# Two residual 3x3 convolutions on 16 images: loads one by one, small products between units, another order of GpSimd and VectorE

### What does this kernel compute?

```python
def _L0_conv_ref(x, w_experts, bias, fc_w, fc_b):
    pooled = x.mean(axis=(2, 3))
    routing = jax.nn.softmax(pooled @ fc_w.T + fc_b, axis=1)
    kernels = jnp.einsum('bn,noihw->boihw', routing, w_experts)
    xp = jnp.pad(x, ((0, 0), (0, 0), (1, 1), (1, 1)), mode='reflect')
    ...                      # 3x3 conv of each image with its own kernel
    return out + bias[None, :, None, None]

def _L1_conv_ref(x, weight_int8, scale_weight, bias):
    n = 2.0 ** (ACTBIT - 1) - 1.0
    scale_input = jnp.max(jnp.abs(x_cl)) / 2.0 ** (ACTBIT - 1)
    x_q = jnp.round(jnp.clip(x_cl / scale_input, -n, n))
    acc = lax.conv_general_dilated(x_q, w_hwio, window_strides=(1, 1), padding=((1, 1), (1, 1)), ...)
    out = acc * (scale_input * scale_weight) + bias
...
x = x + _L0_conv_ref(_gn(x), ...)     # _gn: group norm, 8 groups of 2 channels
x = x + _L1_conv_ref(_gn(x), ...)
```

### What does the change do?

Four things. SyncE issues each load as soon as its own place is copied, between the two stores of a pair, where both loads of a pair waited for both copies. TensorE has the product for the group means ahead of the last pair of an image and the mean sums ahead of the first pair of the next, and waits for a pair's two copies one at a time. GpSimd computes the window sums ahead of the first copy of the next image, and copies the first two chunks of an image in four pieces each. VectorE takes statistics, maxima and the small steps in another order from the image's last two pairs on.

```diff
--- before.py
+++ after.py
@@ -277,28 +277,36 @@
                                                  y[rows, 1, (1 - h) * HALF:(2 - h) * HALF]).then_inc(mid_out[1], 16)
 
                 def image(b, odd, left):
-                    for d in range(KC // 2):
+                    def refill(c):
+
+                        if left > 0 or c < KC:
+                            sp.wait_ge(staged, b * KC + c + 1)
+                        if left == 0 or (left == 1 and c >= KC):
+
+                            if c >= KC:
+                                sp.wait_ge(mid_out[c % 2], SENT[c % 2] * (KC // 2 + 1))
+                            if left == 1 or c < KC:
+                                sp.dma_start(xs[:, c % KC, 0:CW], mid_chunks[c % KC]).then_inc(first_in, 16)
+                        elif c < KC - LEAD:
+                            load_x(b + 1, c + LEAD, 1 - odd)
+                        elif c < KC:
+                            if left > 1:
+                                load_x(b + 2, c - (KC - LEAD), odd)
+                        else:
+                            load_x(b + 2, c - KC + LEAD, odd)
+
+                    for d in range(KC // 2 - 1):
+                        refill(2 * d + 2)
                         store(b, d, 0)
-
-                        if left > 0 or d < KC // 2 - 1:
-                            sp.wait_ge(staged, b * KC + 2 * (d + 2))
-                        for c in (2 * d + 2, 2 * d + 3):
-                            if left == 0 or (left == 1 and c >= KC):
-
-                                if c % KC < 2 and c >= KC:
-                                    sp.wait_ge(mid_out[c % 2], SENT[c % 2] * (KC // 2 + 1))
-                                if left == 1 or c < KC:
-                                    sp.dma_start(xs[:, c % KC, 0:CW], mid_chunks[c % KC]).then_inc(first_in, 16)
-                            elif c < KC - LEAD:
-                                load_x(b + 1, c + LEAD, 1 - odd)
-                            elif c < KC:
-                                if left > 1:
-                                    load_x(b + 2, c - (KC - LEAD), odd)
-                            else:
-                                load_x(b + 2, c - KC + LEAD, odd)
-                        if d == KC // 2 - 1 and left > 0:
-                            load_ends(b + 1)
+                        refill(2 * d + 3)
                         store(b, d, 1)
+
+                    store(b, KC // 2 - 1, 0)
+                    refill(KC)
+                    refill(KC + 1)
+                    if left > 0:
+                        load_ends(b + 1)
+                    store(b, KC // 2 - 1, 1)
 
                 with sp.Fori(0, B // 2 - 1) as g:
                     image(2 * g, 0, 2)
@@ -385,8 +393,15 @@
                 def stage_chunk(b, c, odd):
 
                     pool.wait_ge(conv_done, (b * (KC // 2) + c // 2) * PAIR + (BEGUN - PAIR))
-                    copied = nc.gpsimd.tensor_tensor(stage[:, c % PLACES, :], xs[:, slot_of(c, odd), :], one.to_broadcast([P, G * WP]),
-                                                     ALU.mult)
+                    if c < 2:
+
+                        for a in range(G):
+                            copied = nc.gpsimd.tensor_tensor(stage[:, c % PLACES, a * WP:(a + 1) * WP],
+                                                             xs[:, slot_of(c, odd), a * WP:(a + 1) * WP], one.to_broadcast([P, WP]),
+                                                             ALU.mult)
+                    else:
+                        copied = nc.gpsimd.tensor_tensor(stage[:, c % PLACES, :], xs[:, slot_of(c, odd), :],
+                                                         one.to_broadcast([P, G * WP]), ALU.mult)
                     if c > 0:
                         copied.then_inc(staged, 1)
                         return
@@ -431,8 +446,8 @@
                                 stage_chunk(b, c, odd)
                             stage_below(b, d + 1, odd)
                         elif left > 0:
+                            window_sums(b + 1, 1 - odd)
                             stage_chunk(b + 1, 0, 1 - odd)
-                            window_sums(b + 1, 1 - odd)
                             stage_chunk(b + 1, 1, 1 - odd)
                             stage_below(b + 1, 0, 1 - odd)
                         if left > 0 and d < KC // 2 - 1:
@@ -574,7 +589,6 @@
 
                 pe.wait_ge(consts_in, 16 * 4)
                 group_means(0)
-                mean_sums(0)
 
                 def pair_of_chunks(b, j, e, more):
 
@@ -582,9 +596,15 @@
                     d = b * (KC // 2) + 2 * j + e
 
 
+                    pe.wait_ge(y_done, n + (AHEAD - 1))
+                    if e == 0:
+                        with pe.If(j == 0):
+                            mean_sums(b)
+                    elif more:
+                        with pe.If(j == KC // 4 - 1):
+                            group_means(b + 1)
                     pe.wait_ge(even_weights, b + 1)
-                    pe.wait_ge(staged, n + 2)
-                    pe.wait_ge(y_done, n + (AHEAD - 1))
+                    pe.wait_ge(staged, n + 1)
                     settled()
                     evens(e, 0)
                     if e == 0:
@@ -595,6 +615,7 @@
                     elif more:
                         with pe.If(j == KC // 4 - 1):
                             pe.wait_ge(var_ready, b + 2)
+                    pe.wait_ge(staged, n + 2)
                     settled()
                     evens(e, 1)
 
@@ -604,13 +625,6 @@
                     pe.wait_ge(y_done, n + AHEAD)
                     settled()
                     odds(e, 0)
-                    if more:
-                        with pe.If(j == KC // 4 - 1):
-                            pe.wait_ge(y_done, n + (AHEAD + 1))
-                            if e == 0:
-                                group_means(b + 1)
-                            else:
-                                mean_sums(b + 1)
 
                     pe.wait_ge(firsts_done, 16 * d + 16)
                     settled()
@@ -824,37 +838,39 @@
 
                 def image(b, odd, left):
                     n = b * KC
-                    for d in range(KC // 2):
-                        last = d == KC // 2 - 2
-                        if d and not last:
+                    for d in range(KC // 2 - 2):
+                        if d:
                             greatest(n + 2 * d - 1)
-                        if left > 0 and d < KC // 2 - 1:
-                            if last:
-                                base = image_base(b + 1)
-                                early_means(b + 1, 1 - odd, base)
+                        if left > 0:
                             for i in (2 * d + 2, 2 * d + 3):
                                 statistics(b + 1, i, 1 - odd)
-                        if last:
-                            if left > 0:
-                                late_means(b + 1, 1 - odd, base)
-                            greatest(n + 2 * d - 1)
-                            if left > 0:
-                                variance(b + 1, base)
                         greatest(n + 2 * d)
-                        if last and left > 0:
-                            totals(b + 1, 1 - odd, base)
-                            logits(b + 1, base)
-                            routing(b + 1, 1 - odd, base)
-                            switch_even(b + 1)
-                    if left > 0:
-                        mean_of_y(b + 1, base)
-                        switch_odd(b + 1)
+                    if left == 0:
+                        for k in range(KC - 5, KC):
+                            greatest(n + k)
+                        return
+                    base = image_base(b + 1)
+                    early_means(b + 1, 1 - odd, base)
+                    statistics(b + 1, KC - 2, 1 - odd)
+                    greatest(n + KC - 5)
+                    statistics(b + 1, KC - 1, 1 - odd)
+                    late_means(b + 1, 1 - odd, base)
+                    greatest(n + KC - 4)
+                    totals(b + 1, 1 - odd, base)
+                    variance(b + 1, base)
+                    logits(b + 1, base)
+                    routing(b + 1, 1 - odd, base)
+                    switch_even(b + 1)
+                    greatest(n + KC - 3)
+                    mean_of_y(b + 1, base)
+                    switch_odd(b + 1)
+                    greatest(n + KC - 2)
+                    biases(b + 1, 1 - odd, base)
                     if left > 1:
-                        for i in range(LEAD):
-                            statistics(b + 2, i, odd)
-                    if left > 0:
-                        biases(b + 1, 1 - odd, base)
+                        statistics(b + 2, 0, odd)
                     greatest(n + KC - 1)
+                    if left > 1:
+                        statistics(b + 2, 1, odd)
 
                 with dve.Fori(0, B // 2 - 1) as g:
                     image(2 * g, 0, 2)
```

### What does the profiler show before the change?

One profiled execution on the slowest core, in us unless ns is written; L12 is line 12 of the kernel. 1 busy time (PEld: TensorE's weight loads), 2 busy tenths in 40 slices (PEclk: granted clock), 3 DMA queues, 4 the chain that ended last, 5 costly groups with the idle time before them and its releaser, 6 DMA issues.

```text
span 3245.1 us, 111618 instructions
## 1 busy us (share of the span) xinstructions
PE 2762.8 (85%) x46278; PEld 1101.6 (34%) x46406; DVE 2623.1 (81%) x2855; ACT 1580.8 (49%) x1057; POOL 1189.9 (37%) x854
## 2 busy tenths in 40 slices
PE   1998998899889989988999688888888878888887
PEld 0333333333333333333333233332322222232222
DVE  7777777777877777778775399998888888888888
ACT  0555665556555656655565544443333333333332
POOL 2766666667666666766666300000000000000000
PEclk9999999999999999999999899999999999999999
DMA  7988998999889889988998759999999999999998
GB/s 284 311 292 291 314 316 292 304 315 303 296 301 328 293 289 313 318 293 300 313 316 267 251 241 418 426 419 377 382 384 379 380 382 384 380 381 387 380 384 330
DMA packets 194153, 1079.70 MB, mean 333 GB/s; under 512 B 29280, under 2 KB 29280, under 8 KB 95744
## 3 DMA queue, kind: packets, MB, share of 16 engines
q1 hardware_dynamic: 194048, 1078.73, 91.4%
HBM read 541.74 MB, written 536.87 MB: 332 GB/s over the span
## 4 chain that ended last, share of the span: by engine, by line
PE 41%; DMA 23%; DVE 18%; issue 11%; ACT 4%; SPq 2%; DVEq 1%; POOL 1%; ACTq 0%; POOLq 0%
PE acc L552 19%; DMA xs<-mid 18%; PE acc L534 14%; DMA xs<-in_x 6%; PE acc L657 5%; DVE xs L918 4%; DVE bn L700 4%; DVE y L903 3%; ACT y L500 3%; DVE maxs L792 2%; PE acc L672 2%; PE acc L662 1%; DVE ballots L749 1%; ACT y L464 1%; SPq L265 1%
## 5 line engine op out<-in xcount | busy, mean ns | idle before, releaser
L552 PE MATMUL acc<-stage,w 32*32 32x512 f32 x23808 | 906.0, 622 | 76.0 <-PE acc L552 46.1
L388 POOL TENSOR_TENSOR stage<-xs,cst 128x2056 f32<-128x2056 f32 x256 | 920.3, 3613 | 111.3 <-PE acc L552 108.9
L500 ACT ACTIVATE y<-xs,q_bias,q_scale 128x2048 f32 x256 | 536.1, 2094 | 843.3 <-DMA xs<-mid 725.8
L657 PE MATMUL acc<-stage,w 128*128 128x512 bf16 x2944 | 733.2, 400 | 181.0 <-DVE xs L918 169.0
L792 DVE TENSOR_REDUCE maxs<-squared 128x2048 f32 (+1 forms) x256 | 583.5, 2279 | 351.3 <-ACT squared L469 347.2
L464 ACT ACTIVATE y<-acc,y_bias 128x2048 f32<-128x2048 f32 x256 | 503.5, 1967 | 503.8 <-PE acc L552 319.1
L534 PE MATMUL acc<-stage,w 64*32 64x512 f32 x12288 | 700.0, 594 | 14.8 <-POOL stage L388 11.5
L918 DVE SCALAR_TENSOR_TENSOR xs<-acc,out_scale,xs 128x1024 f32 (+1 forms) x512 | 642.2, 1279 | 67.1 <-PE acc L672 65.1
L700 DVE BATCH_NORM_STATS2 bn<-xs 128x6 f32<-128x512 f32 x1024 | 622.9, 678 | 69.2 <-DMA xs<-in_x 49.4
L469 ACT ACTIVATE squared<-y,minus_mean 128x2048 f32<-128x2048 f32 x256 | 512.7, 2003 | 231.6 <-DVE maxs L792 212.5
L552 PEld LDWEIGHTS acc<-stage,w 32*32 32x32 f32 x23808 | 399.4, 105 | 542.6 <-issue 476.6
(11 more groups left out here) (99 smaller groups left out, 577.8 us busy)
## 6 DMA issues: line engine op xcount, KB each, us to landing
xs<-in_x SPq DMA_DIRECT2D x256, 1028.0 KB, 9.6
xs<-mid SPq DMA_DIRECT2D x256, 1024.0 KB, 14.3
out<-xs SPq DMA_DIRECT2D x256, 1024.0 KB, 12.4
mid<-y SPq DMA_DIRECT2D x256, 512.0 KB, 5.7
mid<-y SPq DMA_DIRECT2D x256, 256.0 KB
mid<-y SPq DMA_DIRECT2D x512, 128.0 KB
edges<-in_ends SPq DMA_DIRECT2D x16, 128.5 KB, 9.0
squared<-in_w_int SPq DMA_DIRECT2D x1, 864.0 KB, 4.6
```

Of the source, the lines that this page charges most:

```text
L388: copied = nc.gpsimd.tensor_tensor(stage[:, c % PLACES, :], xs[:, slot_of(c, odd), :], one.to_broadcast([P, G * WP]), ALU.mult)
L500: nc.scalar.activation(y[:, u % 2, :], xs[:, j * RING + u, 0:CW], ACT.Identity, scale=q_scale[:, bass.ds(b, 1)], bias=q_bias[:, bass.ds(b, ...
L552: made = nc.tensor.matmul(acc[quadrant(2 - 2 * (q // 2) + (h ^ t % 2)), at:at + W], w32[quadrant(r), (3 + dx) * T:(4 + dx) * T], rows[:, d ...
L657: nc.tensor.matmul(acc[:, at(a)], w8[:, tap:tap + P], far(a)[:, dx:dx + W], start=(dx == 0), stop=(dx == 2))
```

### How long did it take before?

| what | value |
|---|---|
| time, median of 3 runs | 3241.85 us (3239.77 to 3244.72) |
| the profiled execution's own time | 3246.87 us |
| span of the profile | 3245.1 us |
| mean granted TensorE clock | 0.962 of full |
| TensorE busy (matmul) | 2762.8 us, 85% |
| VectorE | 2623.1 us, 81% |
| ScalarE | 1580.8 us, 49% |
| GpSimd | 1189.9 us, 37% |
| GpSimd copy of 32 x 514 (L409), mean | 1033 ns |
| DMA read and written | 541.74 MB and 536.87 MB, 332 GB/s |

### What did the forecast say?

TensorE bounds the first conv, DMA close behind. Waits of 7.9 us gone, about 1 us from placing, about 2 us given back: 7 us per period, 105 us over 15 borders, 3241.9 to 3137 us; range 3100 to 3185.

### What happened to the run time?

New time over old: 0.9822, so faster.

The changed kernel takes 3186.91 us (median of 4 runs, 3183.28 to 3194.01); the kernel before, run beside it, 3243.28 us. The ratio is 0.9822, interval 0.9805 to 0.9838: 56 us faster. The profiled execution has a span of 3181.5 us, against 3245.1 us.

The account below looks back on a forecast made before the run.

Parts of the forecast that it names:

- The wait for the group means: At the border of two images, TensorE's 4.00 us wait for spread and 1.9 us lost in the next block would go.
- The bias wait: At the border of two images, TensorE's 2.04 us wait for the bias would go.
- About 1 us more comes from better placing of the small products: At the border of two images, better placing of TensorE's small products would save about 1 us more.
- The second pair's copies: Given back: an image's second pair waits about 2 us for GpSimd's copies, with differences waiting for later VectorE statistics.
- The sum: The period per image would fall by 7 us, over 15 borders 105 us.
- DMA as the limit: An image's 33.6 MB at 342 GB/s gives a floor of 98.3 us, under the expected 105 us; queueing may cost some.
- The way to the other side: Statistics late behind reordered maxima make GpSimd's copies 9.5 us late at each border: 3250 us; chance of slower 0.04.

### Why was the prediction right in direction and wrong in size?

**Main cause of the outcome.** The kernel is 56 us faster (3243.3 to 3186.9 us, ratio 0.9822) because TensorE no longer waits at the border of two images for the last statistics of the next image. The seventh pair of an image, where that wait lay, falls from 19.11 to 13.26 us, 5.85 us. In the mean of 15 borders the wait was 4.53 us, and the block right after it took 5.11 instead of 3.40 us, most of it at half clock (1.2 GHz; at one border the block took 5.32 us at a granted clock of 0.58). This takes two of the change's parts together. The product for the group means moved behind the odds, alone in the kernel before, gives 25 us; the single loads alone give 22 us. With the product put back the changed kernel takes 3262.4 us, and with the loads put back 3241.8 us. VectorE's new order is the third: with the old one it takes 3229.9 us. The parts lean on each other, so what each costs when taken out (75, 55 and 43 us) sums to far more than the gain. GpSimd's two parts, the window sums ahead of the copy and the copies in pieces, were not tried alone.

**The wait for the group means, right.** The prediction expected the wait of 4.00 us for the input of that product to go, and the 1.9 us that the next block lost at half clock. That pair is 5.85 us shorter. Both terms were read at one border, the one with the shortest wait; the longer mean wait is made up for by the smaller mean loss behind it, and by the gap of 0.48 us between two blocks of odds, which the wait had covered.

**The bias wait, right.** The prediction expected TensorE's wait of 2.04 us for ScalarE's bias to go. In the images from the second to the fifteenth, the stretch of the first pair from its evens to its odds falls from 8.23 to 6.00 us, 2.2 us.

**"About 1 us more comes from better placing of the small products", wrong.** This is the step that failed most. The last pair of an image rises from 12.86 to 14.06 us. Its evens now wait 0.55 us for the variance, which VectorE computes behind a maximum and two totals. And the mean sums stood between two blocks of odds, where they cost 0.26 us (7.48 against 7.22 us for the odds of a pair without them), as they fell in part into the gap there; with them at the pair's edge that stretch is 7.96 us, 0.24 us of it a wait. The fourth and the sixth pair rise by 0.14 us each, for which no run shows the cause, and the centre products stay. Instead of -1 us it is about +1.5 us. A product that is moved off a wait still takes its time on TensorE at the new place, and its reader follows it.

**The second pair's copies, right in mechanism, mis-sized.** The prediction gave 2 us back, from GpSimd's copies standing behind differences that wait for statistics which VectorE makes later. Measured, in the images from the second to the fifteenth: TensorE stands idle for 2.2 to 2.5 us ahead of the second pair, and that pair's evens take 1.4 us more (5.40 to 6.75 us). The start of the second pair comes only 1.7 us later after the first pair's odds than before, because before, in six of these images, the odds ran in part at half clock behind the bias wait of 2.04 us (about 8.76 against 7.33 us from their start to the next evens, granted clock 0.8), and that has gone. So it is 3 us in all. The 2 us counted only the wait for the first copy. Left out was what follows it: the wait for the second copy, 3.61 us behind the first, or else half clock. In every second image the granted clock drops to half in that block (0.86 of full over the 12.6 us window of that pair), in the trace right after TensorE stood idle for 2.5 us, in one image for 2.2 us; in the images between, it stood idle for 2.2 us and the clock stayed whole. The window of that pair (us, busy time of PE, PEld, DVE, ACT and POOL, PEclk, DMA share, GB/s), and the waits of TensorE for the second copy, which fall in images whose clock stays whole (total, times, longest):

```profile
941.90:954.50 12.60, 12.12 (x258) 4.94 (x243) 7.33 (x7) 5.31 (x4) 12.60 (x7) 0.86 0.85 294
```

```profile
PE acc L549 <- POOL stage L403: 4.8, 6, 0.8
```

By image, those evens take 7.08 us where the clock dropped and 6.43 us where it did not, against 5.40 us. With the two differences moved behind those copies, and nothing else, the kernel takes 3152.1 us; so this order costs the changed kernel 35 us.

**The sum.** Per image: -5.85 and -2.2 us gone, about +1.5 us for the small products, +3 us for the copies, which is about -3.6 us; the traces have 111.2 to 107.6 us, -3.6 us. The prediction had -7 us: 2.5 us of the difference are the small products and 1 us the copies. Over 15 borders that is 54 us and not 105 us. The period before was also read 0.7 us too long (111.9 us), from a copy of weights whose first instance, in the setup, runs 7.5 us ahead of its image's first matmuls, where the later ones run 2.5 us behind them; the matmuls themselves give 111.2 us.

**DMA as the limit, right but not here.** The prediction named 98.3 us per image as DMA's floor, under what it expected. At 107.6 us DMA did not set the period. With the differences moved and a median period of 103.9 us it begins to: in one image of 109.5 us ScalarE waits 22.4 us for stores of `y` to land, the last load of x, which SyncE issues behind such stores, leaves 2.6 us later than in the median image, and TensorE waits 3.5 us for the means again. That reading rests on the trace alone.

**The way to the other side.** The prediction named GpSimd's copies, late behind the statistics, as the strongest risk of a slowdown, at 9.5 us per border. It was the right place; it came to 3 us.

### What carries over to other kernels?

When work is reordered on one engine, follow each instruction that waits for it on the others: here two instructions of 0.2 us held up 7.2 us of copies that TensorE needed next, and moving them was worth 35 us more. Size a new wait with what comes behind it, the next copy in line and the clock after the idle time, not with its own length alone. And judge the parts of such a change in both directions, alone in the old kernel and taken out of the new one: a filler put between two instructions (the maximum between two statistics) is free only as long as the gap it fills is there.

### What did the runs show of the hardware?

A tiny VectorE operation was held until a large GpSimd one beside it had ended. The product of 24 columns that makes the ballots, a step of the routing (0.18 us alone), took 2.90 us in the kernel before, with a GpSimd copy running from 949.09 us to 952.70 us:

```profile
949.09 3.61 POOL L388 TENSOR_TENSOR stage<-xs,cst 128x2056 f32<-128x2056 f32 x1 [1.91 <-PE acc L552]
...
949.84 2.90 DVE L749 TENSOR_TENSOR ballots<-group_votes,rstd 128x24 f32<-128x24 f32 x1
```

Over the 16 images, in the kernel before and in the changed one (ns, min/median/max):

```profile
L749 DVE TENSOR_TENSOR ballots<-group_votes,rstd x16: 184/2320/3441, 56.1 to 1726.1; 128x24 f32<-128x24 f32 x16
```

```profile
L763 DVE TENSOR_TENSOR ballots<-group_votes,rstd x16: 184/185/188, 56.6 to 1669.6; 128x24 f32<-128x24 f32 x16
...
L777 DVE SCALAR_TENSOR_TENSOR w_next<-we,route,w_next x32: 417/750/1231, 58.8 to 1672.3; 128x192 f32<-128x192 f32 x32
```

The ballots of 949.84 us end at 952.74 us. In the changed kernel no copy runs then, as GpSimd computes the window sums first, and the ballots are at 185 ns. The mixing of the weights, 0.42 us each time in the kernel before, now meets the copy in pieces (1071 ns each) and takes at most 1231 ns. The Trainium skill, "SBUF — State Buffer", section "Who interferes with whom", states that a VectorE instruction with two inputs in SBUF contends with a GpSimd instruction that reads SBUF, that the port they share is an exclusive lock, and that the order of issue decides which of the two blocks. The rows agree with this: these ballots start 0.75 us into the copy, and at all 15 borders of the kernel before the ballots end 0.04 us after the copy beside them. From the end of `spread` to the mixed weights it took 13.5 us before and 9.2 us after; but with VectorE's order put back it took 13.6 us though the ballots stayed at 185 ns, and with the product for the group means put back 15.3 us. So the shorter chain comes of VectorE's order and the product's place together, and not of the faster ballots. No run had the copies whole in the changed kernel, so what the pieces are worth was not tried.
